# A gated attention layer between two sparse feed-forward layers: VectorE's order, the product for Hv, and the bank of the output projection

### What is the reference?

```python
def step(carry, inp):
    hk, hv = carry
    q_t, k_t, v_t, s_t, g_t = inp
    ge = jnp.exp(g_t)
    hk = hk * ge[:, :, None, :] + k_t[..., :, None] * s_t[..., None, :]
    logits = jnp.einsum('bhk,bhkm->bhm', q_t * scale, hk)
    p = jax.nn.softmax(logits, axis=-1)
    hv = hv * ge[..., :, None] + s_t[..., :, None] * v_t[..., None, :]
    o_t = jnp.einsum('bhm,bhmv->bhv', p, hv)
    return ((hk, hv), o_t)
...
o = o * jax.lax.rsqrt(jnp.mean(o * o, axis=-1, keepdims=True) + NORM_EPS) * g_norm_w
return o.reshape(b, t, H * V) @ Wo
```

### What was edited?

Three things change in the attention. VectorE's order within a step: St is made right behind the sum of states, ahead of the decay of Hk, and the transpose of o comes last. The decayed Hv is made by two products over all 128 partitions, each of the sum, the column of decays and the mask of a head's own block, in place of two over 64 partitions that leave the other blocks at the zeros of a first memset. The output projection sums in the second half of bank 6, beside the transposed Pt, with the waits that follow from it.

```diff
@@ up, on TensorE, second feed-forward, tile 1
                         pe.wait_ge(S["PtT_made"], tiles)
+                        pe.wait_ge(S["att_res_added"], tiles)
@@ banks of the attention
-            o_ps, out_ps = bank_o[:, 0:D], bank_o[:, D:2 * D]
-            PtT_ps = bank_PtT[:, 0:D]
+            o_ps = bank_o[:, 0:D]
+            PtT_ps, out_ps = bank_PtT[:, 0:D], bank_PtT[:, D:2 * D]
@@ decay_Hv, on VectorE
-                    if isinstance(t.n, int) and t.n == 0:
-
-                        nc.vector.memset(state[:, :, 1], 0.0)
                     if t.chunk:
...
-                        for z in range(2):
-                            own = slice(z * HD, (z + 1) * HD)
-                            last = nc.vector.tensor_tensor(
-                                state[own, t.slot, 1, :, own], state_sum[own, 1, :, own],
-                                decay_col[own, t.ring].rearrange("p (a c) -> p a c", c=1).broadcast_to([HD, PAIRS, HD]),
-                                ALU.mult)
+                        for a in range(PAIRS):
+                            last = nc.vector.scalar_tensor_tensor(
+                                state[:, t.slot, 1, a], state_sum[:, 1, a], decay_col[:, t.ring, a:a + 1],
+                                own_head[:, :], ALU.mult, ALU.mult)
                         last.then_inc(S["Hv_made"], 1)
@@ VectorE's stages
-                               (mask_AB, 1, 2), (finish, -5), (add_states, 0), (decay_Hk, 1), (turn_o, -3),
-                               (invert_totals, 0), (make_St, 2)],
+                               (mask_AB, 1, 2), (finish, -5), (add_states, 0), (make_St, 2), (decay_Hk, 1),
+                               (invert_totals, 0), (turn_o, -3)],
@@ read_out, on TensorE
                     after(pe, S["o_raw_made"], t, lag=1)
-                    after(pe, S["att_res_added"], t, lag=4)
@@ project_out, on TensorE
-                    after(pe, S["o_raw_made"], t, lag=-3)
+                    after(pe, S["PtT_made"], t, lag=-4)
                     after(pe, S["att_res_added"], t, lag=1)
@@ transpose_Pt, on TensorE
                     after(pe, S["PtT_made"], t, lag=1)
+                    after(pe, S["att_res_added"], t, lag=5)
```

### Where does the old version spend its time?

The page is one execution under the profiler, slowest core; times in us unless marked ns, Lnnn a source line. Parts: engine busy times, 40 slices in busy tenths (PEclk is TensorE's granted clock), DMA queues, the critical chain, the costliest instruction groups (busy, mean ns, idle before and its releaser), DMA issues. The chain is left out here.

```text
span 3060.7 us, 102828 instructions
## 1 busy us (share of the span) xinstructions
PE 2930.8 (96%) x34624; PEld 2555.0 (83%) x34624; DVE 2675.9 (87%) x4371; ACT 1844.9 (60%) x5448; POOL 2050.0 (67%) x3191
## 2 busy tenths in 40 slices
PE   5999999999999999789999999999899999999999
PEld 4888888888888888678888888888688888888888
DVE  7999999999999998378888888888799999999998
ACT  2777777777777777777777777777222222222222
POOL 5788888888888887366666666666655555555553
PEclk9999999999999999899999999999899999999999
DMA  4455555555555555456666666665333333333332
GB/s 107 113 139 137 137 137 137 137 137 137 137 137 137 137 137 140 152 147 171 176 171 174 173 172 175 172 174 150 88 79 76 75 76 77 75 76 77 75 76 58
DMA packets 814248, 387.11 MB, mean 126 GB/s; under 512 B 586068, under 2 KB 748244, under 8 KB 814168
## 3 DMA queue, kind: packets, MB, share of 16 engines
q1 hardware_dynamic: 814168, 386.07, 49.0%
HBM read 184.49 MB, written 134.22 MB: 104 GB/s over the span
## 5 line engine op out<-in xcount | busy, mean ns | idle before, releaser
L767 PE MATMUL banks<-ffn_xT_hl,w_hl 128*128 128x128 f16 x12288 | 729.3, 219 | 0.0
L499 PE MATMUL banks<-w_hl,midT_hl 128*128 128x256 f16 x6144 | 712.8, 273 | 6.4 <-DVE low_hl L687 5.8
L767 PEld LDWEIGHTS banks<-ffn_xT_hl,w_hl 128*128 128x128 f16 x12288 | 703.9, 98 | 3.9 <-issue 0.6
L499 PEld LDWEIGHTS banks<-w_hl,midT_hl 128*128 128x128 f16 x6144 | 595.5, 98 | 75.9 <-DVE midT_hl L681 7.8
L660 DVE TENSOR_TENSOR_SCAN runmax<-restart,banks 128x1024 f32<-128x1024 f32 x256 | 585.5, 2287 | 8.1 <-PE banks L747 0.2
L599 ACT ACTIVATE midT_hl<-banks 128x1024 f16<-128x1024 f32 x256 | 261.7, 1022 | 291.8 <-PE banks L779 291.4
L681 DVE SCALAR_TENSOR_TENSOR midT_hl<-banks,midT_hl 128x1024 f16<-128x1024 f32 x256 | 312.0, 1219 | 90.1 <-ACT midT_hl L599 89.9
L298 POOL TENSOR_TENSOR ffn_xT_hl<-ffn_xT,ffn_xT_hl 128x256 f16<-128x256 f32 x256 | 189.5, 740 | 281.4 <-ACT ffn_xT_hl L293 278.9
L665 DVE TENSOR_TENSOR step<-runmax 128x1024 bf16<-128x1024 f32 x256 | 338.6, 1323 | 8.9
L499 PE MATMUL banks<-wqkfv_hl,att_xT_hl 128*128 128x512 f16 (+1 forms) x1536 | 294.8, 329 | 2.0 <-issue 1.4
L577 POOL TENSOR_TENSOR x_res<-x_res,half_b 128x256 f32<-128x256 f32 x256 | 269.1, 1051 | 17.5 <-DMA x_res<-x 17.3
(11 more groups left out here) (142 smaller groups left out, 6824.5 us busy)
## 6 DMA issues: line engine op xcount, KB each, us to landing
projected<-qkvf_out SPq DMA_DIRECT2D x128, 384.0 KB, 2.4
ffn_xT<-ffn_blocks SPq DMA_DIRECT2D x1024, 32.0 KB, 2.0
gates_d<-gates_out SPq DMA_DIRECT2D x128, 256.0 KB, 2.8
gates<-gates_d SPq DMA_DIRECT2D x128, 256.0 KB, 3.7
qkv<-projected SPq DMA_DIRECT2D x128, 256.0 KB, 2.8
x_in<-in_L_attn_x SPq DMA_DIRECT2D x128, 128.0 KB, 2.6
x_res<-in_L_attn_x SPq DMA_DIRECT2D x128, 128.0 KB, 2.3
x<-x_out SPq DMA_DIRECT2D x128, 128.0 KB, 2.2
```

Source lines behind the costliest of these rows:

```text
L499: last = nc.tensor.matmul(dst, left(lp, k), right(rp, k), start=(k == 0 and lp == rp), stop=(k == blocks - 1 and lp == 1))
L767: nc.tensor.matmul(mid_ps[t.slot][:, cols], w1_hl[:, wp, k, cols], xT_hl[:, t.ring, xp, k], start=(c % PER_BANK == 0 and k == 0 and wp == xp),
```

### How long did it take before?

| | us |
|---|---|
| median of three runs | 3061.09 (3058.4 to 3061.35) |
| the profiled execution's own time | 3062.39 |
| its span in the profile | 3060.7 |
| TensorE busy in the span | 2930.8 (96%) |
| VectorE busy in the span | 2675.9 (87%) |
| TensorE busy in 1600 to 1900 us (attention) | 280.62 of 300 |
| VectorE busy there | 248.68 of 300 |
| ScalarE, GpSimd busy there | 221.02, 205.31 of 300 |

### What was predicted before the run?

The prediction took the ring between TensorE and VectorE, not either's load, to bound the attention phase. Its terms came to 45 us at most, less 7: 3061 - 38 = 3023 us, range 3008 to 3046 us.

### Faster or slower?

The edit hardly moved the run time (-0.17%).

The changed kernel took 3056.61 us (median of 20 runs, 3052.87 to 3063.3) against 3061.47 us before (20 runs): a ratio of 0.9983, with a 95% interval of 0.9977 to 0.9989. It is faster, by 4.9 us. The prediction was 3023 us, 38 us less, with a range of 3008 to 3046 us.

The account below looks back on a forecast made before the run.

Parts of the forecast that it names:

- St early: In the attention phase, St made about a microsecond earlier ends TensorE's wait ahead of its transposition: 34.5 us over 32 groups.
- The output bank: In attention, the readout waits only for the mask product, not the residual sum, 0.32 us earlier: 10 us back.
- Hv: Two 128x128 products ahead of k_low take perhaps 0.6 us, not 1.16; no gain itself, keeps k_low from becoming the next wait.
- The prediction's worst case: In attention, three-operand products take 0.7 us each, k_low comes later, logits wait: 0.3 us more in 96 tiles, 3090 us; slower: 0.05.
- the chain: In attention, evacuation, k_low and the mask product form a chain that doesn't shorten; 7 us taken off the gain.
- The ring between the two engines: Claimed bound of the attention phase: TensorE and VectorE waiting on each other, not the load of either; no size of its own.

### Why was the prediction wrong?

The kernel gained 4.9 us, from 3061.5 to 3056.6 us, and 38 us were forecast, with a range of 3008 to 3046 us. The direction was right, the size wrong, and the direction came from the bank, which alone gave 7 us, not from the step that was to carry the gain. The main cause: making St early, which carried 34.5 of the forecast's 45 us, is worth nothing. With VectorE's old order put back and the rest of the change kept, the kernel took 3055.9 us, and with the new order alone 3074.5 us, 12 us more than before. With the new bank and the old product for Hv the new order cost 9 us (3064.8 against 3055.5 us). Beside the whole rest of the change it gained 3.2 us in 27 even groups, and the first four groups of the phase lost 6.1 us.

In what follows, o_low and q_low are the low halves of o and q, which GpSimd makes behind its decay product, and k_low is that of k, which VectorE makes; product A, the one for the logits, needs q_low and k_low.

**St early (forecast 34.5 us): the step that failed.** The prediction took the time that TensorE stood for St, 24.8 us in 600 us, and called all of it time saved. The wait did go: 0.7 us is left of it. But in one of the two tiles of a group that had it, product A, which follows the transposes and the logits, started 0.06 us behind q_low from GpSimd and 0.14 us behind k_low from VectorE. There was no slack behind the wait, and TensorE would have stood ahead of A instead, as it now does (0.78 us). Only in the other tile, where q_low had ended 2.25 us before A and k_low itself stood for the transposition behind St, did the early St bring what it should, 0.51 us.

The new order also gave time back. From one mask product to the next, a group's four tiles took 6.61, 6.64, 6.86 and 6.39 us before, and 7.06, 6.98, 6.35 and 6.39 us with the order alone. The first two grew by 0.45 and 0.34 us. In them the pair of products for Hv, ahead of k_low, took 1.10 to 1.17 us before and 1.39 to 1.46 us in the new order, with the old form as with the new one. It grew by what it met on GpSimd. Each product of the pair ended about 0.15 us behind the GpSimd operation that it met: in the kernel before, at 1602.41 and 1603.09 us, behind the decay product (1602.27) and o_low (1602.94); in the kernel after, at 1604.38 and 1605.06 us, behind o_low (1604.23) and q_low (1604.90). In the new order the pair thus waits for q_low, and k_low comes 0.41 us behind both. The Trainium skill, SBUF — State Buffer, section "Who interferes with whom", says that a VectorE instruction with two inputs in SBUF contends with a GpSimd instruction that reads SBUF, that the pair of ports they share is an exclusive lock, and that the order of issue decides which of the two blocks. The trace agrees: with GpSimd idle the same pair took 0.57 us (0.60 in the new form).

That the pair ahead of k_low is what held A back was shown by one more run: with the pair for Hv moved behind k_low, the same two tiles fell from 6.93 and 6.85 to 6.46 and 6.28 us. The kernel still took 3051.3 us: the other two tiles grew by 0.65 and 0.20 us, and in one of them St and the decay of Hk now met o_low and q_low and took 0.82 and 0.89 us instead of 0.42.

**The output bank (forecast 10 us): right in the loop, and partly given back.** The prediction had the readout start as soon as the mask product is done, without the residual sum. The bank alone took 0.38 us from one tile in four, 9.8 us in 27 groups, by that mechanism: the readout started 0.06 us behind the mask product. But the kernel as a whole gained 7 us from it (3055.5 against 3062.5 us). The bank needs a new wait of the last phase: its second tile waits for the last residual sum. That row was in the diff, and the prediction left it out of its sum. TensorE at the passage to the last phase, in the kernel after and then in the kernel before:

```profile
2169.09 4.47 PE L768 MATMUL banks<-ffn_xT_hl,w_hl 128*128 128x128 f16 x48 [2.68 <-DVE att_x_out L1196]
```

```profile
2174.54 2.84 PE L767 MATMUL banks<-ffn_xT_hl,w_hl 128*128 128x128 f16 x48
```

In the kernel after TensorE stands 2.68 us for the residual sum, which ended at 2168.82, and the 48 matmuls behind that take 4.47 us where the kernel before takes 2.84 us, at a mean granted clock of 0.66 of full speed from 2169 to 2174 us (0.87 from 2170 to 2180) against 1.00 before; of the two levels, 1.2 and 2.4 GHz, it was at the lower one for a part of that. In each of the six profiled kernels with the new bank this wait took 2.3 to 2.7 us and the 48 matmuls behind it 4.1 to 5.3 us; in the two without it there is no such wait and they took 2.84 us. From the start of the last group on, the kernel before took 937.6 us and the kernel with VectorE's new order alone 937.5 us; the six with the new bank took 941.2 to 943.8 us.

**Hv (forecast no gain by itself, 0.6 us for the pair).** The pair took 0.60 us with GpSimd idle and 1.39 to 1.46 us beside it, and two tiles of three of those that have it are of the second kind. The prediction's worst case, 0.7 us for one product, is what came, in those two: 0.78 and 0.76 us. The pair was also to keep k_low from becoming the next wait, and there k_low became it. The form was not to blame, as the old pair took as long in the new order; with it, and the rest of the change kept, the kernel took 3064.8 us. The new form is worth 8 us there, and nothing in the old order (3055.9 against 3055.5 us for the bank alone). Behind the old pair k_low began 0.04 us after its end, behind the new one 0.08 us before it. The Trainium skill, VectorE: DVE Perf Modes, section "Two Vector instructions with no wait between them", gives a model in which an instruction whose operands start in another group of 32 partitions than the last one's starts only when all earlier ones have finished. The old pair's second product starts at partition 64, and k_low at 0, so the gap agrees with it; no run here tests the model further.

**What was taken off for the chain (7 us).** The chain of evacuation, k_low and mask product was named as something that doesn't shorten, and then priced as a discount without a row for its size. In two tiles of four k_low was the bound, though not for the evacuation: that had ended at 1604.12, and k_low stood behind the pair for Hv until 1604.98. "The ring between the two engines", which the prediction gave as the bound of the phase, was also too short a ring. By the timelines it runs from A over the gate sums through ScalarE's exponents and three operations of GpSimd before it comes back to q_low, k_low and A; no run changed GpSimd's part of it.

**What stays open.** The first four groups of the phase took 120 to 123 us in four of the five profiled kernels with the new order and 114.6 to 115.4 us in the three with the old one, which is where another 5 us of the gain went. With o transposed ahead of the reciprocal they took 115.2 us, and the kernel 3053.2 us. Each is one profiled execution, and ScalarE's waits for the transposed blocks of o fell only from 11.3 to 8.8 us in 1291 to 1412 us, so that late blocks cause it is a guess. The cause of this part is open.

### What carries over to other kernels?

A wait's total is a saving only up to the next thing that isn't ready: for each wait to be removed, look at the operations behind it, and write down when each of their other inputs ended. Here one of A's inputs had ended only 0.06 us before A in one of the two tiles that were to gain. An operation of VectorE with two SBUF inputs has no fixed duration beside a busy GpSimd: before reordering VectorE, lay both timelines side by side and ask what each such operation will meet. When a wait for several engines is charged to one of them, check that one's end against the start.

### What did the runs show of the hardware?

- A VectorE operation with two SBUF inputs that met a GpSimd operation ended 0.15 us behind it for 128 elements a partition (1604.38 against 1604.23 us) and 0.28 us behind it for 256 (1661.58 against 1661.30 us). The pair of products for Hv, ahead of k_low, showed this in every group of 1400 to 2100 us: 0.57 us with GpSimd idle, 1.10 to 1.17 us (the old order) or 1.39 to 1.46 us (the new one) beside it.
- GpSimd operations grow too: its decay product took 0.97 to 0.99 us where it started together with St and met the first product for Hv, 0.83 us where it met the second half of the decay of Hk, and 0.73 us elsewhere.
- An operation with one input in PSUM was not slowed: k_low (that input is the transposed k) took 0.42 us beside q_low, as it did alone.
